# Expert tiles of a decoder layer: loads split into weights first, rows behind them

## The diff under test

`load_tile` is cut in two. `load_weights` waits for the table and for the buffer and issues w1 and w2; `load_rows` waits for the scatters and issues the rows. For the tiles that one call of `load_tiles` may load, all weights are issued first, then all rows. The table entry is read twice for each tile.

```diff
+        def expert_of(t):
+            g, i = TILES[t]
+            return eng.value_load(table[g][0:1, i:i + 1], min_val=0, max_val=(NE * STRIDE // TN + 1) * NE - 1)
+
-        def load_tile(t):
+        def load_weights(t):
             g, i = TILES[t]
             sp.wait_ge("table_step", 16 * g + 12)
             sp.wait_ge("key_ps", 16)
             sp.wait_ge("val_ps", 16)
             sp.wait_ge("w1_out", 16 * NE)
-            sp.wait_ge("scatter", 64 * AFTER[g])
-            sp.wait_ge("zero", 16 * (1 + (NE if AFTER[g] == NB else 0)))
             if t < LATE:
                 sp.wait_ge("y", t + 1 - NW)
-                sp.wait_ge("place", t + 1 - NW)
             else:
                 sp.wait_ge("pv", 8 * NB)
                 sp.wait_ge("turn_o", 2 * NB)
                 sp.wait_ge("y", t + 1 - NL)
-                sp.wait_ge("place", t + 1 - NL)
             event = loaded_in(t)[0]
-            at = eng.value_load(table[g][0:1, i:i + 1], min_val=0, max_val=(NE * STRIDE // TN + 1) * NE - 1)
-            expert = at % NE
-            eng.dma_start(xs_of(t)[:, :, :], xs_dram[bass.ds(at // NE * TN, TN), :].rearrange(
-                "(p n) d -> p n d", p=P)).then_inc(sem[event], 16)
+            expert = expert_of(t) % NE
...
+        def load_rows(t):
+            g, i = TILES[t]
+            sp.wait_ge("scatter", 64 * AFTER[g])
+            sp.wait_ge("zero", 16 * (1 + (NE if AFTER[g] == NB else 0)))
+            sp.wait_ge("place", t + 1 - (NW if t < LATE else NL))
+            eng.dma_start(xs_of(t)[:, :, :], xs_dram[bass.ds(expert_of(t) // NE * TN, TN), :].rearrange(
+                "(p n) d -> p n d", p=P)).then_inc(sem[loaded_in(t)[0]], 16)
...
         def load_tiles(end):
             nonlocal loaded
+            first = loaded
             while loaded < min(end, len(TILES)) and TILES[loaded][0] <= begun:
-                load_tile(loaded)
                 loaded += 1
+            for t in range(first, loaded):
+                load_weights(t)
+            for t in range(first, loaded):
+                load_rows(t)
```

## The program it belongs to

```python
x = x + attention(layernorm(x))
x = x + cross_attention(layernorm(x), ctx, mask)
h = layernorm(x)                                # 4096 tokens x 128
top_v, top_i = top_k(h @ w_router.T, 2)         # of 8 experts
weight = softmax(top_v)
for e in range(8):                              # hidden width 512
    mixed += combine[:, e] * (gelu(h @ w1[e].T + b1[e]) @ w2[e].T + b2[e])
x = x + mixed
```

## Where the time went without the edit

| | us |
|---|---|
| median of 3 timed runs | 760.73 (760.29 to 763.71) |
| span of the profiled execution | 781.5 |
| TensorE (PE) busy in the span | 643.9 (82%) |
| VectorE (DVE) busy | 541.7 (69%) |
| ScalarE (ACT) busy | 412.1 (53%) |
| GpSimd (POOL) busy | 472.7 (60%) |
| stretch 653 to 678: span, PE busy | 25.00, 20.54 |
| stretch 678 to 686: span, PE busy, share of DMA engines | 8.00, 3.37, 0.87 |
| stretch 686 to 752: span, PE busy | 66.00, 62.88 |

### One profiled run, no edit

One profiled execution on the slowest core, in us unless ns is written; L12 is line 12 of the kernel. 1 busy time (PEld: TensorE's weight loads), 2 busy tenths in 40 slices (PEclk: granted clock), 3 DMA queues, 4 the chain that ended last, 5 costly groups with the idle time before them and its releaser, 6 DMA issues.

```text
span 781.5 us, 15733 instructions
## 1 busy us (share of the span) xinstructions
PE 643.9 (82%) x5475; PEld 472.1 (60%) x5475; DVE 541.7 (69%) x1229; ACT 412.1 (53%) x751; POOL 472.7 (60%) x618
## 2 busy tenths in 40 slices
PE   3585889999999989889898989899977977799940
PEld 2462437676575745656555675758564866799940
DVE  8473578887888887887788857575774454545528
ACT  1124565757657556465573756665656542345524
POOL 1111153776957779678686558575767566645545
PEclk9676999999999989899898999998999989989985
DMA  4456557668496771653533866445117385477327
GB/s 165 88 151 197 137 140 204 156 181 198 141 223 144 203 187 61 155 129 111 140 83 100 268 183 161 149 134 150 48 53 248 98 314 170 160 240 223 97 82 256
DMA packets 103917, 123.61 MB, mean 158 GB/s; under 512 B 10101, under 2 KB 79869, under 8 KB 103840
## 3 DMA queue, kind: packets, MB, share of 16 engines
q1 hardware_dynamic: 98432, 113.76, 52.0%
q0 software_dynamic: 4544, 8.47, 3.2%
q10 hardware_dynamic: 864, 0.39, 0.2%
HBM read 74.76 MB, written 48.35 MB: 158 GB/s over the span
## 4 chain that ended last, share of the span: by engine, by line
PE 58%; DVE 18%; ACT 8%; issue 8%; DMA 3%; POOL 2%; another core or an unknown queue 1%; ACTq 1%; SPq 1%; DVEq 0%; POOLq 0%
PE sums L494 9%; PE small L641 9%; PE small L573 7%; DVE max_a L1126 5%; PE big L481 4%; PE big L341 4%; PE big L343 3%; PE big L342 3%; PE small L559 3%; PE big L457 3%; DVE fold_w L1376 2%; DVE buffer L1199 2%; PE big L355 1%; PE small L507 1%; ACT o_or_xs L855 1%
## 5 line engine op out<-in xcount | busy, mean ns | idle before, releaser
L1126 DVE TENSOR_REDUCE max_a<-big 128x4 f32<-128x1024 f32 x100 | 119.5, 1219 | 51.8 <-PE big L457 51.3
L847 ACT ACTIVATE probs<-big 128x1024 f32<-128x1024 f32 x112 | 108.3, 1031 | 61.7 <-PE big L481 55.1
L1577 POOL TENSOR_TENSOR buffer<-buffer,rec_b 128x1024 f32<-128x1024 f32 x32 | 60.9, 1905 | 76.9 <-DVE rec_b L1219 76.9
L1614 POOL DMA_INDIRECT xs_dram<-xn,slots x64 | 65.0, 1015 | 49.4 <-DVE slots L1288 33.2
L494 PE MATMUL sums<-probs,v_cols 128*32 128x256 f32 x1024 | 84.0, 401 | 3.4 <-DVE max_a L1126 3.1
L1569 POOL TENSOR_TENSOR buffer<-buffer,max_b 128x1024 f32<-128x1024 f32 x32 | 61.0, 1905 | 31.4 <-DVE max_b L1203 31.2
L573 PE MATMUL small<-buffer 128*128 128x128 f32 x512 | 61.3, 278 | 0.9 <-DVE buffer L1228 0.9
L573 PEld LDWEIGHTS small<-buffer 128*128 128x128 f32 x512 | 58.4, 192 | 4.1 <-issue 4.0
L641 PE MATMUL small<-setup_or_hidden 128*128 128x128 f32 x432 | 57.0, 288 | 4.4 <-ACT setup_or_hidden L909 2.1
L641 PEld LDWEIGHTS small<-setup_or_hidden 128*128 128x128 f32 x432 | 53.4, 201 | 7.4 <-ACT setup_or_hidden L909 4.1
L1624 POOL DMA_INDIRECT y_dram<-key_or_y,places x40 | 40.8, 1019 | 20.6 <-issue 14.0
(11 more groups left out here) (280 smaller groups left out, 1828.4 us busy)
## 6 DMA issues: line engine op xcount, KB each, us to landing
fold_gh<-w_dram SPq DMA_DIRECT2D x18, 512.0 KB
setup_or_hidden<-w SPq DMA_DIRECT2D x27, 322.0 KB
buffer<-a_all SPq DMA_DIRECT2D x16, 512.0 KB
buffer<-u_all SPq DMA_DIRECT2D x16, 512.0 KB, 6.7
u_all<-buffer SPq DMA_DIRECT2D x30, 256.0 KB, 3.9
parts_dram<-parts SPq DMA_DIRECT2D x32, 192.0 KB
q_stack<-parts_dram SPq DMA_DIRECT2D x32, 192.0 KB
k_stack<-parts_dram SPq DMA_DIRECT2D x32, 192.0 KB
```

The source lines that it names most:

```text
L847: eng.activation(probs[u % NPROB][:, :, :].rearrange("p h s -> p (h s)"), big.at("key", b, u)[:, :], ACT.Exp, scale=SCALE_A).then_inc(sem[ ...
L1126: eng.tensor_reduce(max_a[:, m, h0:h0 + 4].rearrange("p (a half) -> p half a", half=2), big.at("max", b, u)[:, :].rearrange("p (half a t) ...
L1577: eng.tensor_tensor(s_b[:, m, :, :], s_b[:, m, :, :], rec_b[:, m, :].unsqueeze(2).to_broadcast([P, NX, T2]), ALU.mult).then_inc(sem["p_b"], 1)
L1614: eng.indirect_dma_start(xs_dram, bass.IndirectOffsetOnAxis(ap=slots[:, b, at:at + 1], axis=0), xn3[b % 2][:, m, :], None, bounds_check=NE ...
```

## Measured

Run time went up by 1.2%.

The changed kernel takes 771.99 us (median of 4 runs, 769.41 to 773.85) against 761.98 us of before (median of 4, 760.29 to 763.71): ratio 1.012, 95% interval 1.0094 to 1.0146, slower by 10.0 us.

A forecast was written before the change was run, and what follows sets the result against it. TensorE was taken to bound the last opening, at about 3.4 us a tile without slack. Tile 23's late rows gave some 5.7 us of stall, taken as 4.5: 765.2 us, range 760.0 to 769.5; slower by over 0.5% 0.55.

The forecast's parts named there:

- only the last opening matters: Stage openings: two of four, in mid-attention, and the third have slack; the last has none, TensorE pacing about 3.4 us a tile.
- the early weights gain nothing because TensorE wasn't waiting for them: Last opening: weights issued ahead of the rows gain at most 2.35 us, and TensorE was not waiting for them.
- the rows inherit tile 28's wait for the result of tile 20: Last opening, SyncE's queue: tile 23's rows follow six tiles' weights, so wait for tile 28's buffer; 6.1 us from tile 20's result.
- The lead of 2.35 us: Last opening before the change: tile 23's rows issued 2.35 us after the table, the most early weights could gain.
- 4.5 us would be lost: TensorE's stall before tile 23: 6.1 us against 0.33, some 5.7, taken as 4.5 for possible SyncE lag; nothing later returns it.
- a hole of 4.63 us, ScalarE's: Before 685.02, ScalarE idle while loads crowd DMA; strongest opposing case: spread weights shrink it all, perhaps 1 us earlier, 759.7 us.

## Looking back

### Why the prediction had the direction and not the size

**The main cause.** The change puts the rows of tile 23, first of the last stage, at the end of SyncE's program for that opening, behind the weights of six tiles, at 1.68 us a tile, and one wait. They are issued 11.83 us after the table instead of 2.19, land 3.88 us later at 15.71, and are needed at 9.84: 5.87 us late, and the trace shows TensorE idle for 5.74 us, released by these rows. With the last opening put back to go tile by tile and everything else of the change kept, the kernel took 762.16 us (ratio to before 1.0006); with that opening alone split in the kernel before, 770.59 us (1.0095).

**Where the 10 us are.** From the table to the end, the changed kernel's trace takes 106.63 us (771.7 - 665.07), a trace of before that agrees with its timed runs 98.15 (760.4 - 662.25): 8.48 us more.

| stretch | before | after | more |
|---|---|---|---|
| table to turning tile 22 | 6.57 | 6.59 | 0.02 |
| tile 22 to tile 23 (the idle) | 3.44 | 9.33 | 5.89 |
| tile 23 to tile 24 (low clock) | 3.43 | 5.27 | 1.84 |
| tile 24 to the end | 84.71 | 85.44 | 0.73 |

The interval of the ratio is 7.2 to 11.1 us, and 8.5 lies in it. The medians' other 1.5 us was not traced to a place: the time at which a traced execution reaches the table varies, from 658.4 to 665.1 us in four kernels that are the same up to there. Counted from the table to the end in the same way, a trace takes 98.68 us with the last opening tile by tile, 104.08 with the weights of five tiles ahead, 105.86 with the last opening alone split and 104.32 with fewer bytes ahead. What these have over 98.15 is within 1.3 us of what their timed medians lost.

**That only the last opening matters: right.** With the other three openings split and the last one tile by tile the time is that of before (762.16 us, ratio 1.0006).

**That the early weights gain nothing because TensorE wasn't waiting for them: right.** The same run shows it; its weights of tile 23 are issued 0.80 us after the table, ahead of the rows. The lead of 2.35 us that the prediction gave them counts from the start of the table's last instruction; from its end it is 2.19.

**That the rows inherit tile 28's wait for the result of tile 20, and that this sets their time: the path that ended last, but one of two.** In the changed kernel the chain runs this way: SyncE stands for 0.7 us until that result is there at 674.28, and the rows go out 2.79 us later. The prediction left out the other path, SyncE's own issues one after another. At 1.68 us a tile, tile 28's weights would have gone out only 0.73 us earlier without the wait. With tile 28 put behind the rows of the five tiles before it, which takes away its wait and its two loads, 3.68 us of idle and 6.4 us of loss stay (768.16 us). So a sum from tile 20's result alone gives a stall of the right size here, and would wrongly expect none once that wait is gone. No run took the wait away and left all six tiles' weights ahead; from the 0.73 us, some 5 of the 5.74 us of idle would stay, by estimate.

**That 4.5 us would be lost: too small. This is the step that failed: the opening cost 7.7 us.** The sum was 2.18 us from tile 20's result to tile 28's issue, 1.2 for its two weight loads and 2.69 for the landing, less 0.33 that TensorE still worked: 5.7, cut to 4.5 because the first part might be lag. In the changed kernel these are 0.89, 1.90, 3.88 and 0.97, which gives 5.70, and the idle is 5.74. The cut was fair for the first term, but the landing took 1.19 us more and the two weight loads, with the reads of the table entry, 0.70 more. That the uncut 5.7 meets the measured idle is luck: four errors cancel. The delay of tile 23 comes to 5.89 us.

The other part, the lower clock behind an idle, was not in the sum at all and cost 1.84 us. The last tiles before the idle ran at a granted clock of 1.00, the 2.4 GHz level; from 681.00 to 684.74 us it was 0.50, the 1.2 GHz level. Sixteen products with w2 took 3.52 us there instead of 1.95. The Trainium skill, on its page TensorE: Matmul & The Clock Gate, section What's actually happening, lists an idle engine at the lower level and a busy one at the higher; this trace agrees, with 0.50 behind the idle and 1.00 from 686 on.

**That a hole of 4.63 us, ScalarE's, could shrink and pay for the loss: based on a row that doesn't belong to the kernel.** It came from an execution of 781.5 us, some 18 us longer than the longest timed run. A second trace of the same kernel, 760.4 us, has no such hole, and so there was nothing to win back.

**Issue or bandwidth.** The DMA engines were 0.96 busy during the idle, so a backlog was a fair rival. With eight of the twelve weight loads cut to an eighth and the order of issues kept, 1,387 KB instead of 3,468 KB went ahead of the rows. They were issued nearly as late (11.57 us after the table), landed in 2.11 instead of 3.88 us, and 3.72 us of idle stayed (767.93 us). So two thirds of the idle stay with the order of issues and its wait, and one third went with the bytes; what the 1,387 KB still cost is not shown. The Trainium skill's page DMA: Bandwidth & Descriptors, section Issuing engines are not separate DMA queues, calls the time to initiate a DMA "usually small relative to the DMA itself". Here the measurement differs: issuing twelve loads took SyncE from 666.03 to 677.07, 11.0 us with the reads of the table and 0.9 us of waits. By estimate their 3,468 KB (of 1,024 bytes) at the 337 GB/s of the stretch from 675 to 681 take some 10.5 us; the one is as large as the other.

### What to carry to other kernels

When loads of several tiles are issued in one go, the first tile's last load sets when work starts: finish tile 1 before you prefetch tile 6, whatever is ready earlier. Count the issues that come ahead in one engine's program, each at its measured pace, against the consumer's slack, and look at the issuing engine's own timeline for it. Where a wait ended last, ask how far behind it the next path ends: here 0.7 us, so that by estimate taking the wait away would have won little. Add to an idle of TensorE what the clock takes afterwards, and compare a trace's span with the timed runs before you read holes from it.

### What the runs showed of the hardware that was not expected

SyncE needs 0.53 us from one weight load to the next of the same tile, and 1.15 us to the next tile's, where a table entry is read in between: 1.68 us a tile. With an eighth of the bytes in most of the loads it was 1.67 to 1.89 us a tile where no tile's result was waited for.

Rows of 130 KB landed in 2.11 us behind 1,387 KB and in 3.7 to 4.4 us behind the weights of five or six tiles.

One traced execution of the unchanged kernel was 18 to 21 us longer than its timed runs, with ScalarE idle four times for 2.9 to 6.9 us on something remote that the trace doesn't name. It didn't show in the other six traces, one of them of the same kernel, and its cause stays open.
